# Softmax attention by pairs of heads, with the softmax's inverse applied to the outputs

### Which function is being tuned?

```python
q = shape(z @ w_q); k = shape(z @ w_k); v = shape(z @ w_v)      # z = layernorm(x)
scores = einsum('bhqd,bhkd->bhqk', q, k) + position_bias
attn = softmax(scores)
ctx = einsum('bhqk,bhkd->bhqd', attn, v)
x = x + ctx.reshape(B, S, INNER) @ w_o
```

### What was edited?

The stage goes by pairs of heads (16 pairs a group). The fold of `w_v @ w_o` is gone: values are projected 64 wide, and the outputs of a pair go through `w_o` in float32 once a group and sequence. Probabilities are not normalised: the exponential is raised by a constant factor, split into a high part (ScalarE and GpSimd in turn) and a low part (GpSimd), and the two parts are transposed by a DMA each. The inverse of the sums is split in two parts, spread over 64 rows by TensorE (a product of the broadcast inverse with the identity), copied from PSUM by VectorE, and multiplied on VectorE with the output of the pair.

```diff
-PROBS = 8
-SCORES = 4
-TURNS = 8
-NEGS = 4
-OUTPUT_LAG = 7
+PROBS = 4
+SCORES = 2
+TURNS = 4
+NEGS = 2
+OUTPUTS = 2
+OUTPUT_LAG = 4
+Z_PAIR, RESULT_PAIRS = 10, (2, 6)
+OWNERS = BY_ACT, BY_POOL = range(2)
+HIGH_BY = (BY_ACT, BY_POOL)
...
 # VectorE
-            def low_part(i, k):
-                v.wait_ge(part_high[0], pair_use(i, k))
-                for t in range(SEQ_TILES):
-                    ins = v.scalar_tensor_tensor(parts[k % PROBS][:, LOW, t, :], prob[k % PROBS][:, t, :],
-                                                 scaled_inverse[k % PROBS][:, t:t + 1], parts[k % PROBS][:, HIGH, t, :], ALU.mult, ALU.subtract)
-                ins.then_inc(part_low[0], 1)
+            def raise_max(i, p):
+                v.wait_ge(max_done, nth(i, p))
+                v.scalar_tensor_tensor(raised[p % NEGS][:], neg_max[p % NEGS][:], 1.0, raises[:], ALU.mult, ALU.add).then_inc(max_ready, 1)
+            def keep_inverse_high(i, p):
+                v.wait_ge(inverted, nth(i, p))
+                v.scalar_tensor_tensor(inverse_parts[p % PROBS][:, HIGH], inverse[p % PROBS][:].rearrange("p h t -> p t h"), INVERSE_SCALE,
+                                       ones[:], ALU.mult, ALU.mult).then_inc(inverse_high, 1)
+            def keep_inverse_low(i, p):
+                v.wait_ge(inverse_high, nth(i, p))
+                v.scalar_tensor_tensor(inverse_parts[p % PROBS][:, LOW], inverse[p % PROBS][:].rearrange("p h t -> p t h"), INVERSE_SCALE,
+                                       inverse_parts[p % PROBS][:, HIGH], ALU.mult, ALU.subtract).then_inc(inverse_ready, 1)
+            def keep_wide(i, p):
+                v.wait_ge(o_done, nth(i, p))
+                v.tensor_scalar(inverse_wide[p % OUTPUTS][:], o_ps[p % OUTPUTS][:, 1, :], 1.0, None, ALU.mult).then_inc(wide_kept, 1)
+            def normalise_output(i, p):
+                v.wait_ge(wide_kept, nth(i, p))
...
+                v.tensor_tensor(outT[b][:, g * QUAD_PAIRS + n, :], o_ps[p % OUTPUTS][:, 0, :], inverse_wide[p % OUTPUTS][:], ALU.mult)\
+                    .then_inc(o_kept, 1)
...
 # GpSimd
+            def group(i):
+                for p in range(GROUP_PAIRS):
+                    if owner(p) == BY_POOL:
+                        high_part(i, p)
+                    low_part(i, p)
...
 # TensorE
+            def outputs(i, p):
...
+                for c in range(SEQ_TILES):
+                    for a, (v_part, p_part) in enumerate(PASSES):
+                        for h in range(2):
+                            cols = slice((n * 2 + h) * D_HEAD, (n * 2 + h + 1) * D_HEAD)
+                            half = slice(h * D_HEAD, (h + 1) * D_HEAD)
+                            pe.matmul(o_ps[p % OUTPUTS][half, 0, :].rearrange("p (t q) -> p t q", q=P), val[g % 2][:, v_part, b * SEQ_TILES + c, cols],
+                                      probT[p % TURNS][:, p_part, h, :, c, :], start=c == 0 and a == 0,
+                                      stop=c + 1 == SEQ_TILES and a + 1 == len(PASSES))
+            def spread_inverse(i, p):
+                pe.wait_ge(inverse_ready, nth(i, p))
+                for t in range(SEQ_TILES):
+                    for part in (HIGH, LOW):
+                        for h in range(2):
+                            half = slice(h * D_HEAD, (h + 1) * D_HEAD)
+                            each = inverse_parts[p % PROBS][:, part, t, h:h + 1].to_broadcast([P, D_HEAD])
+                            ins = pe.matmul(o_ps[p % OUTPUTS][half, 1, t * P:(t + 1) * P], each, ident_half[:], start=part == HIGH, stop=part == LOW)
+                ins.then_inc(o_done, 1)
+            def result(i, b, bank_free, uses):
...
+                for t in range(SEQ_TILES):
+                    for n in range(HEADS // 2):
+                        ins = pe.matmul((first_ps, second_ps)[b][:, t * D:(t + 1) * D], outT[b][:, n, t * P:(t + 1) * P], wo[:, n, :],
+                                        start=n == 0, stop=n + 1 == HEADS // 2)
```

More of the change, by code:

```diff
@@ L1877, in bias_attention @@
[L1877 to L1882, removed]
@@ L1900, in bias_attention @@
[L1900 to L1904, removed]
+        val = [m.sb(f"val{b}", [P, 2, GT, QUAD * D_HEAD], F16) for b in range(2)]
+        neg = [m.sb(f"neg{b}", [P, 2, SEQ_TILES, SEQ]) for b in range(NEGS)]
+        neg_max = [m.sb(f"neg_max{b}", [P, 2, SEQ_TILES]) for b in range(NEGS)]
@@ new lines, in bias_attention @@
+        raised = [m.sb(f"raised{b}", [P, 2, SEQ_TILES]) for b in range(NEGS)]
+        prob = [m.sb(f"prob{b}", [P, 2, SEQ_TILES, SEQ]) for b in range(PROBS)]
+        total = [m.sb(f"total{b}", [P, 2, SEQ_TILES]) for b in range(PROBS)]
+        inverse = [m.sb(f"inverse{b}", [P, 2, SEQ_TILES]) for b in range(PROBS)]
+        inverse_wide = [m.sb(f"inverse_wide{b}", [P, SEQ]) for b in range(OUTPUTS)]
+        inverse_parts = [m.sb(f"inverse_parts{b}", [P, 2, SEQ_TILES, 2], F16) for b in range(PROBS)]
@@ new lines, in bias_attention @@
+        parts = [m.sb(f"parts{b}", [P, 2, 2, SEQ_TILES, SEQ], F16) for b in range(PROBS)]
+        probT = [m.sb(f"probT{b}", [P, 2, 2, SEQ_TILES, SEQ_TILES, P], F16) for b in range(TURNS)]
+        outT = [m.sb(f"outT{b}", [P, HEADS // 2, SEQ]) for b in range(GROUP_SEQS)]
+        s_ps = [m.ps(f"s_ps{b}", [P, SEQ_TILES, SEQ]) for b in range(2 * SCORES)]
+        o_ps = [m.ps(f"o_ps{b}", [P, 2, SEQ]) for b in range(OUTPUTS)]
+        first_ps = m.ps("first_ps", [P, 512])
+        second_ps = m.ps("second_ps", [P, 512])
@@ new lines, in bias_attention @@
+        link = m.sem("link")
+        w_split_high, w_split_low, ident_ready = m.sem("w_split_high"), m.sem("w_split_low"), m.sem("ident_ready")
+        stats_ready, z_ready = m.sem("stats_ready"), m.sem("z_ready")
+        z_done, z_high, z_low = m.sem("z_done"), m.sem("z_high"), m.sem("z_low")
+        qk_done, qk_high, qk_low = ([m.sem(f"{of}_{key}") for of in ("q", "k")] for key in ("done", "high", "low"))
+        v_done, v_high, v_low = ([m.sem(f"v{b}_{key}") for b in range(GROUP_SEQS)] for key in ("done", "high", "low"))
@@ L1918, in last_group @@
[L1918 to L1931, removed]
+        PASSES = ((HIGH, HIGH), (HIGH, LOW), (LOW, HIGH))
@@ L1972, in quad_of, with early @@
[L1972 to L1991, removed]
+        def early(i, p, n):
+            return isinstance(i, int) and i * GROUP_PAIRS + p < n
@@ L2001, in projection, with projects @@
[L2001 to L2013, removed]
+        def projects(p, ahead):
+            return p % QUAD != QUAD_PAIRS and (p // QUAD + 1 < QUADS or ahead)
@@ L2015, in _, with slot_before, turn_high @@
+        def slot_before(i, p, first, ahead):
+            if p > 0:
+                return (i, p - 1) if projects(p - 1, ahead) else None
+            return None if first else (i - 1, GROUP_PAIRS - 1)
         @block.sync
         def _(sp):
[L2017 to L2022, removed]
+            def turn_high(i, p):
+                sp.wait_ge(p_high[owner(p)], nth_high(i, p))
+                sp.sem_inc(carried, 1)
+                if not early(i, p, TURNS):
+                    sp.wait_ge(o_done, nth(i, p) - TURNS)
@@ L2036, in group, with turn @@
-            def group(i):
-                keep_keys(i)
-                for k in range(GROUP_UNITS):
-                    turn_parts(i, k)
-            group(0)
-            loop_groups(sp, 1, GROUPS, group)
+                turn(p, LOW)
+            def turn(p, part):
+                sp.dma_start_transpose(probT[p % TURNS][:, part].rearrange("p h t c q -> p (h t c) q"),
+                                       parts[p % PROBS][:, part].rearrange("p h t n -> p (h t n)")).then_inc(turned[p % TURNS], 16)
@@ new lines, in copy_for_values, with group @@
+            def copy_for_values(i):
+                sp.wait_ge(z_low, i + 1)
+                sp.sem_inc(carried, 1)
+                if not first_group(i):
+                    sp.wait_ge(v_done[0], v_use(i - 1, QUADS - 1))
+                    sp.sem_inc(carried, 1)
+                sp.dma_start(valueT[:], zT[:]).then_inc(value_ready, 16)
+            def group(i, ahead):
+                for p in range(GROUP_PAIRS):
+                    turn_high(i, p)
+                    turn_low(i, p)
+                    if p == Z_PAIR and ahead:
+                        copy_for_values(i + 1)
@@ L2044, in _ @@
+            copy_for_values(0)
+            group(0, True)
+            loop_groups(sp, 1, GROUPS - 1, lambda i: group(i, True))
+            group(GROUPS - 1, False)
         @block.vector
@@ L2046, in _, with biased_max @@
             chain = Chain(v, link)
+            def biased_max(i, p):
+                g, b, n = place(p)
+                v.wait_ge(s_done, nth(i, p))
+                if not early(i, p, NEGS):
+                    v.wait_ge(exp_ready, nth(i, p) - NEGS)
+                v.sem_inc(max_begun, 1)
+                for h in range(2):
+                    for t in range(SEQ_TILES):
```

(238 more changed lines are left out.)

386 lines of the change are left out of this document (118 added, 268 removed).

### Where does the old version spend its time?

One profiled execution on the slowest core, in us unless ns is written; L12 is line 12 of the kernel. 1 busy time (PEld: TensorE's weight loads), 2 busy tenths in 40 slices (PEclk: granted clock), 3 DMA queues, 4 the chain that ended last, 5 costly groups with the idle time before them and its releaser, 6 DMA issues. The chain is left out here.

```text
span 2864.0 us, 64830 instructions
## 1 busy us (share of the span) xinstructions
PE 2039.1 (71%) x15627; PEld 1453.3 (51%) x15627; DVE 2233.1 (78%) x8251; ACT 1675.9 (59%) x4616; POOL 1738.6 (61%) x2408
## 2 busy tenths in 40 slices
PE   2226888477321888822886899999999999995887
PEld 2215777365221777711565455555555555553565
DVE  4423887688432578857999999999999999997897
ACT  3213444254220444414564889998999989995554
POOL 4553665500556366643553788888788888885565
PEclk9999999788555999965998999999999999998899
DMA  5114333231113333343000576555555555564000
GB/s 171 38 49 114 111 117 109 79 95 50 69 41 72 110 108 114 110 135 104 1 0 1 108 133 139 133 133 133 132 132 132 135 133 133 137 134 98 12 22 26
DMA packets 703425, 272.50 MB, mean 95 GB/s; under 512 B 560020, under 2 KB 688852, under 8 KB 702468
## 3 DMA queue, kind: packets, MB, share of 16 engines
q1 hardware_dynamic: 680628, 229.75, 32.8%
q0 software_dynamic: 17408, 35.82, 4.0%
q10 hardware_dynamic: 5200, 4.84, 0.5%
HBM read 59.31 MB, written 44.24 MB: 36 GB/s over the span
## 5 line engine op out<-in xcount | busy, mean ns | idle before, releaser
L2169 ACT ACTIVATE p_prob<-p_neg,p_neg_max 128x256 f32<-128x256 f32 x1024 | 508.6, 502 | 4.1 <-DVE p_neg_max L2062 3.6
L1032 POOL DMA_INDIRECT results_by_token<-p_e_result,p_e_slot x288 | 285.1, 990 | 229.9 <-DVE p_e_result L975 152.7
L2062 DVE CUSTOM_DVE_ANT_0 p_neg<-p_s_ps,top_bias 128x256 f32<-128x256 f32 x1024 | 381.0, 407 | 0.0
L718 POOL DMA_INDIRECT rows_by_expert<-p_r_z,p_r_target x256 | 247.1, 965 | 199.1 <-issue 111.5
L2073 DVE SCALAR_TENSOR_TENSOR p_parts<-p_prob,p_scaled_inverse,p_parts 128x256 f16<-128x256 f32 x512 | 315.0, 654 | 0.0
L869 PE MATMUL p_e_o_ps<-p_w,p_e_hT 128*128 x2304 | 293.0, 279 | 11.6 <-issue 10.8
L2261 POOL TENSOR_TENSOR p_parts<-p_prob,p_parts 128x512 f16<-128x512 f32 x256 | 297.1, 1161 | 0.0
L906 ACT ACTIVATE p_e_hT<-p_e_h_ps,p_b 128x256 f32<-128x256 f32 x576 | 229.5, 476 | 110.7 <-PE p_e_h_ps L860 58.6
L2291 PE MATMUL p_o_ps<-p_probT,p_val 128*128 128x256 f16 x1024 | 282.4, 276 | 15.5 <-DMA p_probT<-p_parts 10.1
L869 PEld LDWEIGHTS p_e_o_ps<-p_w,p_e_hT 128*128 128x128 f32 x2304 | 275.9, 195 | 20.8 <-issue 18.4
L2292 PE MATMUL p_o_ps<-p_probT,p_val 128*128 128x256 f16 x1024 | 279.7, 273 | 0.0
(11 more groups left out here) (280 smaller groups left out, 5756.8 us busy)
## 6 DMA issues: line engine op xcount, KB each, us to landing
p_e_z<-rows_by_expert SPq DMA_DIRECT2D x144, 129.0 KB
p_e_affine<-p_affine SPq DMA_DIRECT2D x144, 128.0 KB
p_got<-results_by_token SPq DMA_DIRECT2D x64, 256.0 KB, 2.9
p_e_b<-p_b SPq DMA_DIRECT2D x144, 64.0 KB
p_probT<-p_parts SPq DMA_TRANSPOSE x512, 2.8
results_by_token<-p_e_result,p_e_slot POOLq DMA_INDIRECT x288
p_r_w<-in_w SPq DMA_DIRECT2D x2, 2048.0 KB, 8.4
p_w<-in_w SPq DMA_DIRECT2D x2, 2048.0 KB, 11.8
```

The costliest lines, as they stand in the source:

```text
L718: pool.indirect_dma_start(dram_rows, bass.IndirectOffsetOnAxis(ap=target[s][:, r, k:k + 1], axis=0), z[s][:, r, k, :], None).then_inc(scat ...
L1032: pool.indirect_dma_start(dram_results, bass.IndirectOffsetOnAxis(ap=slot[q][:, t:t + 1], axis=0), result[q % 2][:, t, :], None).then_inc( ...
L2062: ins = v.tensor_tensor_reduce(neg[k % NEGS][:, t, :], s_ps[k % SCORES][:, t, :], bias[:, t, h, :], -1.0 / SCORE_SCALE, HUGE, ALU.add, ALU ...
L2169: ins = act.activation(prob[k % PROBS][:, t, :], neg[k % NEGS][:, t, :], ACT.Exp, bias=neg_max[k % NEGS][:, t:t + 1], scale=-1.0, accum_ou ...
```

### How long did it take before?

| | before |
|---|---|
| time, median of 3 | 2870.57 us (2861.31 to 2872.86) |
| profiled execution: time, span | 2865.66 us, 2864.0 us |
| whole span, busy: TensorE, VectorE, ScalarE, GpSimd | 71%, 78%, 59%, 61% |
| bias attention | about 1,580 to 2,625 us of the span |

### What was predicted before the run?

VectorE was taken to bound the bias attention at 3.98 us a pair, falling to 3.46; with level engines and shared banks 3.7 was expected, so 256 x 0.36 = 92 us off: 2,780 us predicted, range 2,700 to 2,875.

### What happened to the run time?

The edit cost 4.9% of the run time.

The changed kernel takes 3016.36 us (median of 9 runs) against 2870.96 us of the kernel before beside it: 1.0493 of its time, 95% interval 1.047 to 1.0516. It is 145 us slower; its profiled span is 3017.0 us.

A forecast was written before the change was run, and what follows sets the result against it.

The forecast's parts named there:

- VectorE bounds the stage, and its own work falls: In the bias attention, VectorE's 3.98 us a pair set the pace; a net 0.52 off would leave 3.46 us.
- The small operations cost what a reciprocal costs, 0.30 us for two more: On VectorE, two more small operations a pair were priced by the reciprocal, adding 0.30 us together.
- GpSimd takes all low parts, 3.3 us a pair, off the critical path: GpSimd's load: 2 x 1.16 us plus four 0.48 us conversions every second pair, 3.3 us, level with VectorE and ScalarE.
- Column halves overlap: TensorE's second product would overlap in array halves as the scores do, twelve of 271 ns in 0.83 us.
- The path on which they do not, and TensorE becomes the bound at 4.2 us: Without overlap, TensorE's second product, spread and f32 bursts would bound at 4.2 us a pair, about 2,905 us in all.
- Level engines and the round trip through two shared banks cost 0.24 us a pair: Three level engines and projection, high part and low part passing through two shared banks would make 3.7 us a pair, not 3.46.
- The copy on VectorE costs 0.35 to 0.4 us: VectorE's copy of the spread inverse, half as wide as an eviction, would take 0.35 to 0.4 us; with the multiplication 0.75.

### Why was the prediction wrong?

The main cause of the slowdown: two small operations of VectorE, which split the inverse into its high and low part on 128x4 elements, stand still whenever GpSimd is in the middle of one of its 128x1024 operations, until that operation ends. They take 0.47 and 0.69 us on the mean instead of the 0.15 and 0.16 that they take with next to nothing on GpSimd: 0.32 + 0.53 = 0.85 us in each of 256 pairs, 218 us, on an engine that is busy 93% of the stage. With GpSimd's operations cut to 8 columns, and VectorE's program untouched, the kernel went from 1.0493 to 0.9945 of the time before, 157 us. With them cut in quarters, and all the work still done, it went to 1.0112.

Point by point:

- *VectorE bounds the stage, and its own work falls.* Right. The prediction had 3.46 us a pair; the measured busy time is 746.5/174 = 4.29, less the 0.85 of standing still 3.44. With nothing long on GpSimd it was 3.55.
- *The small operations cost what a reciprocal costs, 0.30 us for two more.* This is the step that failed. The two splits alone took 0.47 + 0.69 = 1.16 us, and their 0.85 of standing is as large as the step from the predicted 3.46 us of VectorE to the measured 4.29, 0.83. Of 174 reciprocals 52 began while a GpSimd operation ran and still took 0.16 us; the splits have the same number of elements and do not share this. The price of a small operation cannot be taken from another form of the same size while another engine runs. The low part of the probabilities in the kernel before gave a sign of it, on 128x256 elements each time: 0.47 us in the 60 of 394 that met no GpSimd operation, and 0.69 in the median of all.
- *GpSimd takes all low parts, 3.3 us a pair, off the critical path.* Over-sized (2.69 us), and only half right: GpSimd had 42% idle, but the length of its instructions decided how long VectorE stood.
- *Column halves overlap.* Right: twelve second products take as much busy time as the twelve scores. The path on which they do not, and TensorE becomes the bound at 4.2 us, did not come about; TensorE is busy 75%. The time ended on that side for another reason.
- *Level engines and the round trip through two shared banks cost 0.24 us a pair.* Under-sized for what would be left without the standing: with GpSimd's operations cut to 8 columns VectorE was idle 0.45 us a pair, by the rows mostly behind the 3.84 us bursts of the float32 output product; half of it (46.4 of 90.5 us in 800) is a wait for a buffer that the burst still reads. So the change without its main cost comes out level with the kernel before, not 92 us faster: at 0.9945 in that run, and at 0.998 in one that makes all parts but has none of these small operations on VectorE, the inverse being split on GpSimd and the probabilities not raised.
- *The copy on VectorE costs 0.35 to 0.4 us.* Right, 0.39; but putting it on ScalarE gave 1.0551 of the time before, because VectorE then waits for ScalarE to come to it (88 of 800 us). The copy is not the cause.

The Trainium skill, page "SBUF — State Buffer", section "Who interferes with whom", says that a VectorE instruction with two SBUF inputs contends with a GpSimd instruction that reads SBUF, and that the one that comes second blocks until the first has ended. This case's trace agrees: of 174 splits that read two SBUF tensors, 138 met a running GpSimd operation, and nearly all of these ended 16 to 21 ns behind it. The same section says that an instruction with at most one SBUF input, outside the modes that use both ports, does not contend; the trace agrees for the copy from PSUM (0.39 us with and without a running GpSimd operation) and for the multiplication (0.42).

### What carries over to other kernels?

Before giving GpSimd more work beside a busy VectorE, list VectorE's operations that work from SBUF to SBUF, small ones above all, and price each at its own length plus a part of the running GpSimd instruction, not by its size. Short GpSimd instructions can be worth more busy time on GpSimd: four of 256 columns in place of one of 1024 cost GpSimd 30% more busy time a pair here, and gave back about 110 us. And look where a stalled operation lies: 0.85 us of standing in the splits went with 0.60 us a pair (4.60 against 4.00 with 8 columns on GpSimd), but leaving out an operation of 0.75 us between the maximum and the exponential gave back 0.89. What makes that place dearer was not found.

### What did the runs show of the hardware that was not expected?

- One input does not make a VectorE operation safe: an addition of a constant from SBUF to SBUF (128x4, float32) took 0.76 us on the mean behind GpSimd's operations, as much as the form with two inputs (0.75). The reciprocal, also one input from SBUF to SBUF, took 0.16 in the same run, also where it began beside a running GpSimd operation. The Trainium skill, page "VectorE: DVE Perf Modes", section "What auto-detection actually checks", says that an operation with a single source can take a mode that uses both ports when source and destination are in SBUF, with outermost dimensions that are both even or equal; the two rows agree with that for the addition, but no run here shows the mode itself.
- One GpSimd conversion of 128x1024 took 1.12 us, where four of 128x256 took 4 x 0.48 = 1.92 us; the subtraction 2.13 against 4 x 0.67 = 2.69 us. How much of the latter is GpSimd standing behind VectorE was not measured.
